# Attention: turning the value products' output on VectorE in 32 by 32 blocks instead of on TensorE

## The diff under test

ScalarE copies the value products to one buffer `out_sb`; VectorE turns it in 32 by 32 blocks, so that partition 32h + i holds, for head h, query 32b + i in block b. Reciprocal and product then read SBUF, and stand at later steps (4 and 7 instead of 2 and 6). TensorE's four transposes per chunk go, and with them their place in the ring of banks. The store becomes four DMAs, one for each head, in runs of 16 numbers (64 bytes), and the rows in DRAM are ordered by token.

```diff
--- before.py
+++ after.py
@@ -58,6 +58,7 @@
 REGION = TOKENS + P
 SLOTS = TILES + EXPERTS - 1
 RECORD = D + 16
+SQUARE = 32
 
 
 def wait(eng, semaphore, value):
@@ -154,16 +155,11 @@
     users += [("piece", 1, n) for n in range(2)] + [("max", 0, 0)] + [("piece", 1, n) for n in range(2, early)]
     for u in range(UNITS):
         for s in range(len(places) // 3):
-            if s == 2 and u:
-                users.append(("out", u - 1, 1))
-            if s == 6:
-                users.append(("out", u, 0))
             if s == 9 and u + 1 < UNITS:
                 users.append(("max", u + 1, 0))
             of = u + (1 if s < OWN_STEPS else 2)
             for slot in range(3 * s, 3 * s + 3):
                 users += [("piece", of, n) for n in places[slot] if of < UNITS]
-    users.append(("out", UNITS - 1, 1))
 
 
     free = users.index(("piece", UNITS - 1, len(pieces) - 1)) + 1
@@ -663,7 +659,7 @@
         sp.dma_start(self.res[:, odd], self.x_blocks[i]).then_inc(self.res_in[odd], 16)
         for g in range(GROUPS):
             sp.dma_start(self.heads[:, odd, :, g], self.scratch["heads"][batch * GROUPS + g, odd].rearrange(
-                "p (t e) -> p t e", t=BT)).then_inc(self.heads_in[odd], 16)
+                "(t p) e -> p t e", p=P)).then_inc(self.heads_in[odd], 16)
 
     def turn_heads(self, pe, i, batch, odd):
         nc = self.nc
@@ -921,9 +917,10 @@
         b = Bufs(nc, ctx)
         probs = b.sb("probs", [P, RING, GROUP, BLOCK])
         v_ones = b.sb("v_ones", [P, RING, SEQ_TILES, GROUP, 2 * DK])
-        out_t = b.sb("out_t", [P, 2, BLOCK])
-        recip = b.sb("recip", [P, 2, BT, GROUP])
-        heads_out = b.sb("heads_out", [P, 2, BT, GROUP, DK])
+        out_sb = b.sb("out_sb", [P, BLOCK])
+        out_t = b.sb("out_t", [P, BLOCK])
+        recip = b.sb("recip", [P, 2, BLOCK // SQUARE])
+        heads_out = b.sb("heads_out", [P, 2, BLOCK // SQUARE, DK])
         scores_ps = b.ps("scores_ps", [P, 2, 2, BLOCK])
         out_ps = b.ps("out_ps", [P, BLOCK])
 
@@ -948,8 +945,9 @@
                 if isinstance(u.i, int) and u.i < 0:
                     return
                 sp.wait_ge(normed, 2 * u.i + c + 1)
-                sp.dma_start(scratch["heads"][u.i, c],
-                             heads_out[:, c].rearrange("p t h d -> p (t h d)")).then_inc(heads_stored[c], 16)
+                rows = scratch["heads"][u.i, c].rearrange("(b i) (h d) -> h i b d", i=SQUARE, h=GROUP)
+                for h in range(GROUP):
+                    sp.dma_start(rows[h], heads_out[SQUARE * h:SQUARE * (h + 1), c]).then_inc(heads_stored[c], 16)
 
             def step(u):
                 load(u.ahead(2))
@@ -961,7 +959,7 @@
                     f.load_shared(sp, f.sh_up, "sh_up")
                 if u.i in (GROUPS + 4, GROUPS + 6):
                     for c in range(2):
-                        sp.wait_ge(heads_stored[c], 16 * GROUPS)
+                        sp.wait_ge(heads_stored[c], 16 * GROUP * GROUPS)
                     odd = (u.i - GROUPS - 4) // 2
                     f.load(sp, odd, 0, odd)
                 store_heads(u.ahead(-1), 1)
@@ -973,7 +971,7 @@
             each_unit(step)
             store_heads(Unit.number(UNITS - 1), 1)
             for c in range(2):
-                sp.wait_ge(heads_stored[c], 16 * UNITS)
+                sp.wait_ge(heads_stored[c], 16 * GROUP * UNITS)
 
         @block.tensor
         def _(pe):
@@ -1008,23 +1006,10 @@
                                             probs[:, s % RING, h, n0:], start=(mt == 0), stop=last_of_chunk)
                 last.then_inc(pv_done, 1)
 
-            def turn_out(u, c):
-                if isinstance(u.i, int) and u.i < 0:
-                    return
-                pe.wait_ge(out_copied, 2 * u.i + c + 1)
-                m.bank_free(pe, "out", u.i, c)
-                for t in range(BT):
-                    last = nc.tensor.transpose(m.bank("out", u.i, c)[:, t * P:(t + 1) * P], out_t[:, c, t * P:(t + 1) * P], ident[:])
-                last.then_inc(out_turned, 1)
-
             def step(u):
                 for s in range(STEPS):
                     behind = u if s else u.ahead(-1)
                     ahead = u.ahead(1) if s < OWN_STEPS else u.ahead(2)
-                    if s == 2:
-                        turn_out(u.ahead(-1), 1)
-                    if s == 6:
-                        turn_out(u, 0)
                     if s == 9:
                         m.turn_max(pe, u.ahead(1))
                     if (u.i, s) == OPEN["turn_heads"]:
@@ -1049,7 +1034,6 @@
             each_unit(step)
             f.count_ranks(pe, 0, 0, 0)
             times_v(Unit.number(UNITS - 1), STEPS - 1)
-            turn_out(Unit.number(UNITS - 1), 1)
 
         @block.scalar
         def _(act):
@@ -1065,8 +1049,8 @@
                 if isinstance(u.i, int) and u.i < 0:
                     return
                 act.wait_ge(pv_done, STEPS * u.i + (BT if c == 0 else STEPS))
-                wait(act, out_turned, 2 * u.i + c - 1)
-                nc.scalar.copy(out_t[:, c], out_ps[:]).then_inc(out_copied, 1)
+                wait(act, out_turned, 2 * u.i + c)
+                nc.scalar.copy(out_sb[:], out_ps[:]).then_inc(out_copied, 1)
 
             def step(u):
                 for s in range(STEPS):
@@ -1085,24 +1069,36 @@
 
         @block.vector
         def _(dve):
+            def turn_out(u, c):
+                if isinstance(u.i, int) and u.i < 0:
+                    return
+                k = 2 * u.i + c
+                dve.wait_ge(out_copied, k + 1)
+                wait(dve, normed, k)
+                nc.vector.transpose(out_t[:], out_sb[:]).then_inc(out_turned, 1)
+
             def normalise(u, c):
                 if isinstance(u.i, int) and u.i < 0:
                     return
                 k = 2 * u.i + c
                 dve.wait_ge(out_turned, k + 1)
-                wait(dve, heads_stored[c], 16 * u.i)
-                rows = m.bank("out", u.i, c).rearrange("p (t h e) -> p t h e", t=BT, h=GROUP)
-                nc.vector.reciprocal(recip[:, c], rows[:, :, :, DK]).then_inc(recip_done, 1)
+                wait(dve, heads_stored[c], 16 * GROUP * u.i)
+                rows = out_t[:].rearrange("p (b e) -> p b e", e=SQUARE)
+                nc.vector.reciprocal(recip[:, c], rows[:, :, DK]).then_inc(recip_done, 1)
                 dve.wait_ge(recip_done, k + 1)
-                nc.vector.tensor_tensor(heads_out[:, c], rows[:, :, :, :DK],
-                                        recip[:, c].unsqueeze(3).to_broadcast([P, BT, GROUP, DK]),
+                nc.vector.tensor_tensor(heads_out[:, c], rows[:, :, :DK],
+                                        recip[:, c].unsqueeze(2).to_broadcast([P, BLOCK // SQUARE, DK]),
                                         ALU.mult).then_inc(normed, 1)
 
             def step(u):
                 for s in range(STEPS):
                     if s == 2:
+                        turn_out(u.ahead(-1), 1)
+                    if s == 4:
                         normalise(u.ahead(-1), 1)
                     if s == 6:
+                        turn_out(u, 0)
+                    if s == 7:
                         normalise(u, 0)
                     if s == OWN_STEPS:
                         m.combine(dve, u.ahead(1))
@@ -1125,6 +1121,7 @@
 
             each_unit(step)
             f.find_place(dve, 0, 0, 0)
+            turn_out(Unit.number(UNITS - 1), 1)
             normalise(Unit.number(UNITS - 1), 1)
             f.make_score(dve, 0, 0, 0)
 
@@ -1727,7 +1724,7 @@
 
     scratch = {
         "qk": [nc.dram_tensor(f"{n}_parts", [UNITS, PARTS, GD, SEQ], BF16).ap() for n in "qk"],
-        "heads": nc.dram_tensor("heads_rows", [UNITS, 2, P, BT * GD], F32).ap(),
+        "heads": nc.dram_tensor("heads_rows", [UNITS, 2, BLOCK, GD], F32).ap(),
         "rows": nc.dram_tensor("expert_rows", [EXPERTS * REGION, RECORD], F32).ap(),
         "sums": nc.dram_tensor("expert_sums", [EXPERTS * REGION, D], F32).ap(),
     }
```

## The program it belongs to

```python
logits = jnp.einsum('bhnd,bhmd->bhnm', Q, K) * scale
logits = jnp.where(causal, logits, -jnp.inf)
probs = jax.nn.softmax(logits, axis=-1)
attn = jnp.einsum('bhnm,bhmd->bhnd', probs, V)
attn = attn.swapaxes(-3, -2).reshape(*x.shape[:-1], D)
```

## The kernel as it stood

| what | value |
|---|---|
| time, median of 3 | 1023.3 us (1023.15 to 1023.7) |
| profiled execution: time, and its span | 1023.55 us, 1021.7 us |
| busy in the span: TensorE, VectorE, ScalarE, GpSimd | 96%, 69%, 47%, 36% |
| DMA packets, of them under 512 B | 79,819, 28,048 |
| store of a chunk of heads: from issue to landing, median | 1.9 us |
| loads of the stacks in one unit: start of issue, here and in the next unit | 286.26 us, 314.80 us |
| negated maxima for the next unit: start of issue, time to landing | 310.88 us, 1.9 us |
| first scores of the next unit (weight load) | 316.14 us |
| last chunk of the attention: product on VectorE, store issued | 574.70 us, 575.15 us |

### Profiler output for the unedited kernel

One profiled execution on the slowest core, in us unless ns is written; L12 is line 12 of the kernel. 1 busy time (PEld: TensorE's weight loads), 2 busy tenths in 40 slices (PEclk: granted clock), 3 DMA queues, 4 the chain that ended last, 5 costly groups with the idle time before them and its releaser, 6 DMA issues. The chain is left out here.

```text
span 1021.7 us, 19098 instructions
## 1 busy us (share of the span) xinstructions
PE 983.3 (96%) x6302; PEld 587.8 (58%) x6302; DVE 703.3 (69%) x1741; ACT 475.7 (47%) x685; POOL 363.8 (36%) x483
## 2 busy tenths in 40 slices
PE   7998899999999999999999799999999999999993
PEld 4555343444434444344443366666666999999993
DVE  5887888888888888888884166666665445545442
ACT  2553267666676666766667422212222333333330
POOL 7994232222212222222213213444443234333342
PEclk9998799999999999999999899999999999999997
DMA  7798433345554564534700357222162222222220
GB/s 288 179 243 190 68 56 58 60 57 84 94 95 69 84 96 68 96 59 71 145 12 13 121 174 249 84 84 83 42 212 72 63 80 70 75 77 69 78 80 21
DMA packets 79819, 100.15 MB, mean 98 GB/s; under 512 B 28048, under 2 KB 66448, under 8 KB 76400
## 3 DMA queue, kind: packets, MB, share of 16 engines
q1 hardware_dynamic: 66208, 72.65, 34.2%
q10 hardware_dynamic: 8576, 12.58, 3.7%
q0 software_dynamic: 4944, 13.77, 3.5%
HBM read 65.86 MB, written 32.70 MB: 96 GB/s over the span
## 5 line engine op out<-in xcount | busy, mean ns | idle before, releaser
L1061 ACT ACTIVATE probs<-scores_ps 128x1024 f32<-128x1024 f32 (+3 forms) x384 | 290.5, 809 | 139.1 <-PE scores_ps L987 137.2
L301 DVE TENSOR_REDUCE maxima<-max_ps 128x1 f32<-128x512 f32 (+2 forms) x352 | 232.0, 687 | 39.2 <-PE max_ps L259 20.6
L259 PE MATMUL max_ps<-k_stack,q_stack 96*128 96x512 bf16 (+3 forms) x768 | 222.8, 333 | 1.9 <-DVE maxima L296 0.5
L1152 POOL TENSOR_SCALAR_AFFINE_SELECT probs<-probs 128x512 f32<-128x512 f32 x128 | 81.3, 635 | 323.6 <-ACT probs L1061 323.6
L987 PE MATMUL scores_ps<-q_stack,k_stack 99*128 99x512 bf16 (+3 forms) x768 | 183.0, 328 | 3.0 <-PEq L359 1.6
L1007 PE MATMUL out_ps<-probs,v_ones 128*32 128x512 f32 (+3 forms) x1536 | 164.1, 499 | 2.3 <-POOL probs L1152 1.8
L296 DVE CUSTOM_DVE_ANT_0 masked_out<-max_ps,mask_wide 128x384 bf16<-128x384 f32 (+1 forms) x256 | 151.5, 622 | 20.3 <-PE max_ps L259 17.7
L259 PEld LDWEIGHTS max_ps<-k_stack,q_stack 96*128 96x128 bf16 x768 | 74.7, 97 | 150.0 <-DVE maxima L296 55.6
L1448 ACT ACTIVATE silu<-gate_ps 128x512 f32<-128x512 f32 x71 | 42.4, 597 | 233.0 <-PE gate_ps L1361 135.7
L987 PEld LDWEIGHTS scores_ps<-q_stack,k_stack 99*128 99x128 bf16 x768 | 69.5, 99 | 52.8 <-ACT probs L1061 8.0
L1528 DVE TENSOR_TENSOR hidden_t<-silu,up_ps 128x512 f32<-128x512 f32 x39 | 26.8, 688 | 99.9 <-PE up_ps L1374 99.9
(11 more groups left out here) (170 smaller groups left out, 1260.8 us busy)
## 6 DMA issues: line engine op xcount, KB each, us to landing
k_stack<-k_parts SPq DMA_DIRECT2D x96, 128.0 KB, 4.5
q_stack<-q_parts SPq DMA_DIRECT2D x96, 128.0 KB, 7.4
q_parts<-parts SPq DMA_DIRECT2D x32, 192.0 KB, 3.2
k_parts<-parts SPq DMA_DIRECT2D x32, 192.0 KB, 3.2
rows_in<-expert_rows SPq DMA_DIRECT2D x39, 136.0 KB, 2.1
sums_in<-expert_sums SPq DMA_DIRECT2D x39, 128.0 KB, 2.0
x_t<-in_x_cols SPq DMA_DIRECT2D x8, 512.0 KB, 10.9
heads_rows<-heads_out SPq DMA_DIRECT2D x32, 128.0 KB, 1.9
```

Source lines behind the costliest of these rows:

```text
L259: last = nc.tensor.matmul(part, self.q_stack[:ROWS, u.slot, h0 + k, t * P:(t + 1) * P], self.k_stack[:ROWS, u.slot, h0 + k, chunk * BLOCK: ...
L301: nc.vector.tensor_reduce(self.maxima[:, u.slot, chunk, h0:h0 + heads, t], self.bank("piece", u.i, n)[:, :heads * keys].rearrange("p (h k) ...
L1061: nc.scalar.activation(probs[:, s % RING, 2 * pair:2 * pair + 2, n0:], scores_ps[:, pair, :, n0:], ACT.Exp).then_inc(exp_done, 1)
L1152: nc.gpsimd.affine_select(out=tile, in_=tile, compare_op=ALU.is_ge, fill=0.0, base=0, pattern=[[0, GROUP], [1, P]], channel_multiplier=-1) ...
```

## Expected

TensorE was taken to bound the attention; of 14 us saved there 7 to 9 us would remain, less 2 to 3 us at its end, about 6 us faster: 1017 us, 8 times in 10 between 1008 and 1034 us.

## Measured

Change in run time: -0.41%.

The changed kernel takes 1019.69 us (median of 10 runs, 1016.26 to 1020.67), against 1023.5 us before (10 runs, 1021.48 to 1024.84). The ratio is 0.9959, with a 95% interval of 0.9947 to 0.9971: 0.3 to 0.5% faster, 3 to 5 us. The profiled execution took 1020.62 us, with a span of 1018.9 us against 1021.7 before, so the two traces show 2.8 us of the difference.

The account below looks back on a forecast made before the run.

Parts of the forecast that it names:

- TensorE's saving: Attention: four transposes per half unit removed from TensorE, 0.44 us a turn, 0.88 us a unit, 14 us in 32 turns.
- What of it remains: Attention: some bank releases are delayed, so half to two thirds of the 14 us is gained, 7 to 9 us.
- VectorE's price: Attention, VectorE: block transpose of 128x512 added, 0.65 to 0.75 us; net 0.55 us a turn, 1.1 us a unit.
- one credit: Attention, VectorE: reciprocal and product, reading SBUF instead of PSUM, may lose 0.1 us of 247 and 424 ns.
- The end of the attention: Last store, in four parts and 64-byte runs, lies open and lands 2 to 3 us later than now.
- The feared path: Stores of 2,048 pieces delay the negated maxima; each unit waits 1 to 2 us, kernel about 1040 us; slower 0.26.

## Afterwards

### Why the prediction was right in its direction, and which step was mis-sized

The kernel became faster because TensorE, which sets the pace of the attention, lost four transposes per half unit; it gained only about a third of what was saved, because VectorE, which took the work over, came late to two things that TensorE waits for. The prediction said 1017 us, within 1008 to 1034; 1019.69 us was measured, 3.8 us faster than the medians of before instead of about 6.

- **TensorE's saving was sized rightly.** The prediction took 0.44 us per turn from the distance between two starts, 0.88 us a unit. (The unit of 28.5 us that it read was the long one of 28.54 us; the others take 28.36.) In the trace of the changed kernel TensorE runs 0.44 us earlier after the place of the first turn and 0.84 us after that of the second.
- **What of it remains was mis-sized; this is the step that failed.** The prediction compared averages, VectorE's 26.1 us of work with a period of 27.6 us, and let half to two thirds of 14 us remain, 7 to 9 us. It expected some banks to be given back later, but did not look which, and the combining of the maxima is not in it. Measured was 0.29 of 0.84 us a unit (28.36 to 28.07 us), and the attention's last copy came 4.29 us earlier. The main cause is the place of VectorE's work, not its amount, which was no more than predicted: VectorE is marked busy for 25.6 us a unit (100.25 of 110 us, for a unit of 28.07). A unit has 12 steps; at the start of step 8 VectorE combines the partial row maxima, which TensorE transposes in step 9. From step 6 to this combining VectorE has no idle time to speak of; the turn and the normalising stand in that stretch, so a bank of the ring of three is given back late and the combining, for which TensorE stands still in step 9, is late as well: 0.26 and 0.29 us a unit. With the reciprocal and the product of that chunk moved behind the combining, and nothing else, a unit took 27.60 us and the kernel 1013.61 us: TensorE was 0.85 us ahead of the kernel before at the transpose of the maxima. A further turn of 0.70 us cost 0.75 us a unit in step 2, 0.46 us in step 6, and nothing in step 1, where VectorE waits for TensorE.
- **An engine that is not full can still hold up another.** The Trainium skill's page "Perfetto Trace Analysis", section "Optimizing Scalar/DVE Operations", treats the case that ScalarE or VectorE causes bubbles on other engines without being saturated. This trace shows such a case: with VectorE busy for 100.25 of 110 us, TensorE's transpose of the maxima waited for it 12 times of 12.
- **VectorE's price was nearly right, but one credit did not come.** The block transpose was estimated at 0.65 to 0.75 us and takes 0.70 us. That the range held is partly luck: the two figures it was built on, 0.32 us for 128 columns and 687 ns for 512, add up to 0.84 us for 512 columns (0.32 + 0.52). The prediction let reciprocal and product lose 0.1 us together by reading SBUF; they did not: 247 and 424 ns became 241 and 425 ns. So a turn costs VectorE 0.63 us, from its start to the next operation's, and not 0.55 us net. The Trainium skill's page "VectorE: DVE Perf Modes", section on the TRN2 errata, gives (N + 151)/0.96 ns for an fp32 sum of two tensors, 424 ns for N = 256 as an estimate from it. The trace agrees with it for a product, from either memory.
- **The end of the attention was slightly over-priced.** The last store was to land 2 to 3 us later; from the last product to TensorE's next weight load 1.62 us came on top (2.79 to 4.41 us). This error went the other way than that on the attention and hid a part of it.
- **The feared path did not come about.** It was that stores of 2,048 pieces hold up the negated maxima and stop each unit. They landed 1.9 us after issue, as before, and the scores of the next unit did not wait for them.

The sum by the traces: 4.29 us gained in the attention, less 1.62 us at its end, is 2.67 us, against 2.8 us between the spans.

### What to carry to other kernels

An operation moved to an engine with idle time on average is free only where that idle time lies: ahead of the next thing that the pacing engine waits for, a buffer or a result. Read the timeline of the receiving engine from the place of the new operation to that wait; where it runs without a pause, much or all of the operation comes out (here 0.46 and 0.75 us a unit for one of 0.70 us), and a place behind that wait may cost little: moving a reciprocal and a product of 0.24 and 0.43 us there made a unit 0.47 us shorter. Setting both engines' instants against the start of a repeated unit, before and after, shows in a few numbers where a gain is made and where it is given back.

### What the runs showed of the hardware that was not expected

- The fp32 product of 128x256 on VectorE takes 424 ns with an operand in PSUM and 425 ns with both in SBUF; the reciprocal of 128x16, 247 and 241 ns.
- A block transpose of 128x512 fp32 is 0.70 us from start to end, but the reduction behind it starts 0.63 us after its start (301.28 and 301.91 us).
- Stores in runs of 64 bytes: 62,977 packets more in the whole kernel raised the DMA engines' share in the stretch 230 to 340 us only from 0.50 to 0.57, and each of the four parts of a store lands 1.9 us after its issue (median), as the whole store did before. SyncE takes 1.92 us to issue the last four.
